# A two-layer graph attention kernel: the place of a head's ratio exponential, of one mask word operation, and of the weight splits in the stage between the layers

## The chip, the core and the metric

The kernel runs on one core of one Trainium2 chip. The metric is device time in microseconds (us), the median over runs. The engines are called as the profile calls them: PE is TensorE (PEld its weight loads), DVE is VectorE, ACT is ScalarE, POOL is GpSimd, and SP issues the transfers. An instruction of one engine waits on semaphores that instructions of the others raise; each engine works its own list in order.

## What is computed

Two attention layers over a graph of 2048 nodes with 512 features, each behind a layer norm and added to its input. Cut to what matters:

```python
h = relu(layernorm(x))
# layer 0: 16 heads of 32
seq = (h @ W_seq).reshape(N, 16, 32)
scores = leaky_relu(s1[:, :, None] + s2[:, None, :], 0.2)   # s1, s2: seq against a1, a2
attn = softmax(scores + (1 - adj) * MASK)
x = x + elu(concat(attn @ seq) @ W_out + b_out)
# layer 1: 8 heads of 64, the same attention, then elu and four dense layers
h = relu(layernorm(x))
Wh = h @ W[head]; e = leaky_relu(e_src[:, None] + e_dst[None, :], 0.2)
enc = elu(softmax(where(adj > 0, e, NEG)) @ Wh)
x = x + mlp(enc)
```

## The kernel before

The leaky relu has two branches, and exp of a sum is a product, so no score matrix is made. For each head every key tile (128 keys) is compared with all queries: a byte per pair says which branch holds. With the adjacency mask this gives two 0/1 matrices, `t_buf` and `u_buf`, in eight bits, and PE multiplies them with the values, weighted by the key's factor of either branch and split into three bf16 parts (`parts`). Per query the second sum is then scaled by a ratio of exponentials (`ratio`) and added to the first, and the whole is divided by its last column.

The program is five blocks, one after another; a block begins when every engine has ended the one before.

`first_transform` (before 93 us in the profile) makes values, scores and mask. `attention` for layer 0 (93 to 515 us) has 16 heads of one unit each; a unit is 8 chunks of 2 key tiles. `middle` (515 to 643 us) does the output product, elu, residual, layer norm and the products of layer 1, node tile by node tile. `attention` for layer 1 (643 to 1018 us) has 8 heads of two units (halves of the queries), a unit being 4 chunks of 4 key tiles. `mlp` ends it.

In `attention`, per chunk: ACT compares most key tiles (line 269), DVE some (line 362; in layer 0 tiles 3, 7 and 15 of each head). In the very first unit DVE also compares the tiles in `first_dve_tiles`: (1, 5) in layer 0, (2, 3, 6) in layer 1. DVE then masks the chunk (`masks`, line 385) and makes `u_buf` (`rest`, line 396 or 399; in layer 0 chunk 0 has none, as `m_chunks` is (0,)). DVE's order is written out in `head`: masks(c), compare(c+1), rest(c), then whatever `SPLIT_AT` and `CUTS` put there (`split_first`, the value splits of lines 168, 298 and 305). The results of a unit stay in PSUM; `drain` (line 418) sums them at chunk 1 of the next unit, group by group, and PE's first products of that next unit wait for it (`group_free`). `take_ratio` (line 238) makes `ratio` on ACT from `zr`, which DVE has ready only behind chunk 1 of the first unit (lines 509 and 512); ACT calls it after its compares of chunk 2. DVE waits for it before the second head. `keep_warm` (line 657) multiplies the identity with itself; its result goes nowhere.

In `middle`, step s of PE's loop turns tile s of the layer's output (line 1334, waits for DVE's `a_rest` of the tile before), multiplies tile s-1 with W_out (lines 46 to 48), turns the normalised tile s-3 (line 1355) and multiplies tile s-4 with the next layer's weights (lines 683 to 686). Each matrix goes in two parts: ACT takes the high part, DVE the rest. ACT's and DVE's loops have matching steps: `a_part`/`a_rest` for tile s, `normal` (tile s-2, waits for POOL's `rstd`), `add_bias` (line 1226, waits for the product), `exp_of`, `h_rest`, and `residual` (lines 1230, 1234 and the layer norm's statistics). The splits of layer 1's weights (`w`, and `wa` for the scores) stand at s = 1: on ACT behind `exp_of(0)` (lines 1189, 1191), on DVE behind `residual(0)` (`split_w`, lines 1273, 1276). The second half of layer 0's last head is summed from PSUM by `sum_last` (line 1248) at s = 2 and finished by `scale_last` at s = 3 to 6; PE needs it for tile 8.

Of the kernel before, what the change touches and what calls it, by code (L numbers as in the profile page):

```python
# [4 lines left out]
fp32 = mybir.dt.float32  # L5
# [21 lines left out]
S2 = 16  # L27
# [24 lines left out]
def attention(nc, tag, H, D, UNITS, m_chunks, dve_tiles, first_dve_tiles, mask, v, sc, small, g, s_rows, s1_rows, t_buf, u_buf, s1,  # L52
# [118 lines left out]
    with nc.Block() as block:  # L171
# [57 lines left out]
        def _(act):  # L229
# [15 lines left out]
            def unit(m, b, half, first=False):  # L245
# [13 lines left out]
                for c in range(NC):  # L259

                    if c < NC - 1:
                        act.wait_ge(chunk_done, (NC - 1) * u + c + 1)
                    else:
                        act.wait_ge(group_done, NG * u + NG)
                    for jt in range(CH * c, CH * (c + 1)):
                        if jt not in act_tiles[b] or (first_unit and jt in first_dve_tiles):
                            continue

                        act.activation(t_buf[:, half, jt, :].bitcast(i8), s1[:, b, half * QN:(half + 1) * QN],  # L269
                                       ACT.Sign if mean is not None else ACT.Identity, bias=shift[:, 0, b, jt:jt + 1],  # L270
                                       scale=-1.0 if mean is not None else BIG
                                       ).then_inc(first_compared if first_unit else act_compared, 1)
                    if mean is not None and half == 1 and c == 0 and (b or not first):
                        exp_output(2 * m + b - 1)
                    if first_unit and c == 2:
                        take_ratio()
# [14 lines left out]
        def _(dve):  # L291
# [189 lines left out]
            def head(m, b, first=False, last=False):  # L481
# [5 lines left out]
                for n in range(CHUNKS):  # L487
# [7 lines left out]
                    masks(m, b, half, c)  # L495

                    if c < NC - 1:
                        compare(m, b, half, c + 1)
                    elif half == UNITS - 1 and ND and after:
                        take_shift(*head_after)  # L500
                    if before and n == 2:
                        normalise(*head_before, steps=(1,))
                    elif n == 3 and mean is None and last and b:
                        normalise(*head_before, steps=(3,))
                    rest(m, b, half, c)
                    if first_unit and CH * (c + 1) in CUTS[1:-1]:
# [53 lines left out]
        def _(pe):  # L560
# [76 lines left out]
            if mean is None:  # L637
                pe.wait_ge(group_free, NG * H + 1)
                keep_warm(nc, ps[:, 0, :], ident, 16)

# [410 lines left out]
def middle(nc, tag, x_dram, x2_dram, v, out_w, out_parts, out_b, w, wa, sums, ratio, w_parts, a_parts, z, e, xs, xn, h_parts, stats,  # L1051
# [43 lines left out]
    with nc.Block() as block:  # L1095
# [41 lines left out]
        def _(act):  # L1137
# [37 lines left out]
            for k in range(KT):  # L1175
                act.activation(out_parts[0][:, k, :], out_w[:, k, :], ACT.Copy).then_inc(out_high, 1)
                if k == 0:
                    a_part(0)
            act.wait_ge(const, 1)
            for s in range(1, NT + 4):  # L1180
# [4 lines left out]
                if s - 1 < NT:  # L1185
                    exp_of(s - 1)
                if s == 1:
                    for k in range(KT):
                        act.activation(w_parts[0][:, k, :, 0:QF], w[:, k, :].rearrange("p (q f) -> p q f", q=2),
                                       ACT.Copy).then_inc(w_high, 1)  # L1190
                    act.activation(w_parts[0][:, :, :, QF:WQ], wa[:, :].rearrange("p (k q c) -> p k q c", q=2, c=S2),
                                   ACT.Copy).then_inc(wa_high, 1)
                if s >= 4:
# [9 lines left out]
        def _(dve):  # L1203
# [64 lines left out]

            def split_w():

                for k in range(KT):
                    dve.wait_ge(w_high, k + 1)
                    nc.vector.tensor_tensor(w_parts[1][:, k, :, 0:QF], w[:, k, :].rearrange("p (q f) -> p q f", q=2),
                                            w_parts[0][:, k, :, 0:QF].bitcast(fp32), ALU.subtract).then_inc(w_low, 1)
                dve.wait_ge(wa_high, 1)
                nc.vector.tensor_tensor(w_parts[1][:, :, :, QF:WQ],
                                        wa[:, :].rearrange("p (k q c) -> p k q c", q=2, c=S2),
                                        w_parts[0][:, :, :, QF:WQ].bitcast(fp32), ALU.subtract).then_inc(w_low, 1)
# [3 lines left out]
            for k in range(KT):  # L1282
# [3 lines left out]
                if k == 0:  # L1286
                    a_rest(0)
            dve.wait_ge(const, 2)
            for s in range(1, NT + 3):
                if s < NT:  # L1290
                    a_rest(s)
                if 2 <= s < NT + 2:
                    normal(s - 2)
                if s - 1 < NT:
                    add_bias(s - 1)
                if s >= 3:
                    h_rest(s - 3)
                if 3 <= s < 7:
                    scale_last(s - 3)
                if s - 1 < NT:  # L1300
                    residual(s - 1)
                if s == 1:
                    split_w()
                if s == 2:
                    sum_last()
            dve.wait_ge(rows_out, 4)
# [7 lines left out]
        def _(pe):  # L1314
# [12 lines left out]
            for s in range(NT + 4):  # L1327
# [19 lines left out]
                if s == 0:  # L1347
                    keep_warm(nc, ps[:, 1, :], ident, 20)
                if 3 <= s < NT + 3:
# [243 lines left out]
def build(nc, x, adj_t, w_seq, wt_seq, a_0, w_out, b_out, w_1, wt_1, a_1, w_14, w_23, b4, out):  # L1593
    with ExitStack() as ctx:
# [60 lines left out]
        with ExitStack() as part:  # L1655
# [6 lines left out]
                        (w[:, :, :], w_1.rearrange("(k p) f -> p k f", p=P))]  # L1662
            attend(0, "a0", 16, 32, 1, (0,), ((3, 7, 15), (3, 7, 15)), (1, 5), v0, prefetch=prefetch,
                   prefetch_late=[(out_b, b_out.partition_broadcast(P))],
# [56 lines left out]
```

## Time and profile before

| | us |
|---|---|
| median of 3 runs | 1099.45 (1099.19 to 1102.37) |
| profiled execution, its own time | 1099.81 |
| its span, first to last instruction | 1097.8 |
| busy: PE / DVE / ACT / POOL | 1055.2 / 939.4 / 801.8 / 86.3 |
| layer 0's attention, PE's first product to the next block's start | 99.73 to 514.9 |
| middle stage | 514.9 to 643 |
| layer 1's attention, PE's first product to the next block's start | 650.46 to 1018.1 |

The page gives shares over the whole span. To see what an edit is worth one reads the timeline of each engine in the stretch that the edit touches: an item is a run of like instructions with its start, its length, and in brackets how long the engine stood idle before it and who ended that.

### The profile page before, as it was taken

The page shows a single profiled execution, that of the slowest core. Times are in us where ns is not written, and L with a number is a line of the kernel's source. Part 1 is how long each engine was busy: PE and PEld are TensorE (multiplying, and loading weights), DVE is VectorE, ACT ScalarE, POOL GpSimd, SP SyncE. Part 2 cuts the span into 40 slices and gives each one's busy share as a digit, 9 for nine tenths or more (in the row PEclk, how much of TensorE's full clock was granted, in tenths as well). Part 3 has the DMA queues.
Part 4 walks back from the last instruction along what each step waited for, and adds up shares of the span by engine and source line. Part 5 has one row for each costly group of instructions (what it writes and reads, how often), then busy time and mean ns, then how long its engine had stood idle before and what let it go on. Part 6 is the DMA issues. An engine that isn't in the chain of part 4 may idle for free. (4 is left out here: it accounts for less than half of the span.)

```text
span 1097.8 us, 32163 instructions
## 1 busy us (share of the span) xinstructions
PE 1055.2 (96%) x14176; PEld 1024.4 (93%) x14176; DVE 939.4 (86%) x1116; ACT 801.8 (73%) x734; POOL 86.3 (8%) x108
## 2 busy tenths in 40 slices
PE   8998999999999999999799979999999999999797
PEld 8888999999999999999699979999999999999685
DVE  4867999999999999996887758898898898986666
ACT  3665999999999999992333359696786967862553
POOL 1100011111111111100022310000000000000000
PEclk8998999999999999999999999999999999999999
DMA  9844111111111111101222110010101101000412
GB/s 355 317 174 159 43 41 42 41 41 41 41 49 67 45 41 41 41 2 32 69 85 78 58 42 11 29 40 1 40 4 37 39 2 39 20 21 20 153 58 96
DMA packets 20799, 70.19 MB, mean 64 GB/s; under 512 B 1856, under 2 KB 2496, under 8 KB 15680
## 3 DMA queue, kind: packets, MB, share of 16 engines
q1 hardware_dynamic: 20000, 67.12, 16.9%
q8 instruction: 112, 1.84, 0.7%
q10 hardware_dynamic: 672, 1.11, 0.3%
q14 instruction: 15, 0.12, 0.0%
HBM read 59.64 MB, written 8.59 MB: 62 GB/s over the span
## 5 line engine op out<-in xcount | busy, mean ns | idle before, releaser
L624 PE MATMUL ps<-a0parts,a0t_buf 128*128 128x99 bf16 (+1 forms) x4096 | 402.2, 213 | 5.1 <-DVE sums L418 2.1
L269 ACT ACTIVATE a0t_buf<-s,a0shift 128x2048 int8<-128x2048 f32 x206 | 391.9, 1989 | 2.7 <-ACT a0shift L252 2.5
L624 PEld LDWEIGHTS ps<-a0parts,a0t_buf 128*128 128x128 fp8e4 x4096 | 379.1, 96 | 7.4 <-issue 7.4
L624 PE MATMUL ps<-a1parts,a1t_buf 128*128 128x195 bf16 x2048 | 362.0, 250 | 3.8 <-issue 3.8
L625 PE MATMUL ps<-a1parts,a1u_buf 128*128 128x195 bf16 x2048 | 362.0, 249 | 0.0
L625 PE MATMUL ps<-a0parts,a0u_buf 128*128 128x99 bf16 x3584 | 332.4, 207 | 0.0
L625 PEld LDWEIGHTS ps<-a0parts,a0u_buf 128*128 128x128 fp8e4 x3584 | 329.9, 96 | 0.0
L269 ACT ACTIVATE a1t_buf<-s,a1shift 128x1024 int8<-128x1024 f32 x253 | 264.7, 1135 | 1.3 <-ACT a1shift L255 1.2
L624 PEld LDWEIGHTS ps<-a1parts,a1t_buf 128*128 128x128 fp8e4 x2048 | 197.0, 96 | 4.1 <-issue 4.1
L625 PEld LDWEIGHTS ps<-a1parts,a1u_buf 128*128 128x128 fp8e4 x2048 | 196.8, 96 | 0.0
L385 DVE TENSOR_TENSOR a0t_buf<-a0t_buf,mask 128x2048 uint16<-128x2048 uint16 x128 | 155.3, 1214 | 1.6 <-ACT a0t_buf L269 0.6
L418 DVE TENSOR_REDUCE sums<-ps 128x264 f32<-128x792 f32 (+1 forms) x94 | 113.8, 1249 | 39.4 <-PE ps L625 39.2
L385 DVE TENSOR_TENSOR a1t_buf<-a1t_buf,mask 128x2048 uint16<-128x2048 uint16 x64 | 78.1, 1220 | 4.1 <-ACT a1t_buf L269 3.2
L399 DVE TENSOR_TENSOR a1u_buf<-a1t_buf,mask 128x2048 uint16<-128x2048 uint16 x64 | 78.3, 1224 | 1.9
L396 DVE TENSOR_SCALAR a0u_buf<-a0t_buf 128x2048 uint16<-128x2048 uint16 x112 | 77.5, 692 | 2.2
L625 PE MATMUL ps<-a0parts,mask 128*128 128x99 bf16 x512 | 70.9, 207 | 0.0
L243 ACT ACTIVATE sums<-sums 128x1024 f32<-128x1024 f32 (+1 forms) x8 | 8.1, 1007 | 79.2 <-DVE sums L464 79.2
L362 DVE TENSOR_SCALAR a0t_buf<-s,a0shift 128x2048 uint8<-128x2048 f32 x50 | 64.0, 1281 | 0.0
L625 PEld LDWEIGHTS ps<-a0parts,mask 128*128 128x128 fp8e4 x512 | 48.9, 95 | 0.0
L1467 ACT ACTIVATE p_o<-ps,s 128x512 f32<-128x512 f32 (+1 forms) x40 | 24.9, 687 | 24.6 <-PE ps L48 24.6
L657 PE MATMUL ps<-ident 128*128 128x128 f32 x244 | 35.6, 311 | 6.5 <-PEq L171 2.4
L657 PEld LDWEIGHTS ps<-ident 128*128 128x128 f32 x244 | 34.2, 226 | 7.2 <-issue 5.6
(191 smaller groups left out, 1348.1 us busy)
## 6 DMA issues: line engine op xcount, KB each, us to landing
s<-s_rows SPq DMA_DIRECT2D x22, 1024.0 KB, 4.8
t_adj<-in_adj_t SPq DMA_DIRECT2D x16, 1024.0 KB, 6.2
t_xs<-in_x SPq DMA_DIRECT2D x16, 256.0 KB, 3.9
m_xs<-in_x SPq DMA_DIRECT2D x16, 256.0 KB, 2.8
x<-m_xs SPq DMA_DIRECT2D x16, 256.0 KB, 2.0
mask<-x SPq DMA_DIRECT2D x4, 1024.0 KB, 9.4
out<-mask SPq DMA_DIRECT2D x8, 512.0 KB, 2.8
t_wt<-in_wt_seq ACTq DMA_DIRECT2D x1, 1024.0 KB, 7.8
```

The costliest lines, as they stand in the source:

```text
L243: act.activation(sums[:, its, D1 + 1:2 * D1], sums[:, its, 0:D], ACT.Exp).then_inc(exp_ready, 1)
L269: act.activation(t_buf[:, half, jt, :].bitcast(i8), s1[:, b, half * QN:(half + 1) * QN], ACT.Sign if mean is not None else ACT.Identity, b ...
L362: nc.vector.tensor_scalar(t_buf[:, half, jt, :], s1[:, b, half * QN:(half + 1) * QN], shift[:, 1, b, jt:jt + 1], *how).then_inc(done, 1)
L385: nc.vector.tensor_tensor(t, t, mk, ALU.bitwise_and).then_inc(t_ready, 1)
L396: nc.vector.tensor_scalar(words(u_buf[:, half, at:at + CH, :]), words(t_buf[:, half, jts, :]), 1, 0x4040, ALU.logical_shift_right, ALU.bit ...
L399: nc.vector.tensor_tensor(words(u_buf[:, half, at:at + CH, :]), words(t_buf[:, half, jts, :]), words(mask[:, jts, half * QN:(half + 1) * QN]),
L418: nc.vector.tensor_reduce(sums_of(b)[:, it:it + 4, :].rearrange("p k (m d) -> p k m d", m=2), psum[:, 4 * g * TW:4 * (g + 1) * TW].rearran ...
L624: nc.tensor.matmul(out_t, t_tile, t_values, start=(jt == 0 and first_in_bank), stop=False)
L625: last = nc.tensor.matmul(psum[:, it * TW + W3:it * TW + 2 * W3], others, moving(b, slice(other_values, other_values + 1)), start=False, s ...
L657: nc.tensor.matmul(to[:, 0:P], ident[:, :], ident[:, :], start=True, stop=True)
L1467: act.activation(to[:, h, :], ps[:, BANK[n][h], :], ACT.Relu, bias=bias).then_inc(high[n], 1)
```

## The change

Layer 0 and layer 1, `attention`: ACT calls `take_ratio` behind the last chunk of the first unit, not behind chunk 2. In the first unit DVE's `rest(0)` comes ahead of `compare(1)`; as layer 0 has no `rest(0)`, this moves something in layer 1 alone. Layer 0's `first_dve_tiles` go from (1, 5) to (1,): ACT compares tile 5 of the first head. The filler at the end of layer 0 goes from 16 products to 6.

`middle`: ACT takes the high parts of `w` and `wa` right behind those of W_out, ahead of `a_part(1)`. DVE takes the low parts of k = 0 to 2 ahead of its loop, and k = 3 and `wa` at s = 1 between `add_bias(0)` and `residual(0)`. `sum_last` moves from the end of s = 2 to s = 1 behind `a_rest(1)`, and `scale_last` one step earlier. The filler in front of PE's step 1 goes from 20 products to 15.

```diff
@@ -272,7 +272,7 @@
                                        ).then_inc(first_compared if first_unit else act_compared, 1)
                     if mean is not None and half == 1 and c == 0 and (b or not first):
                         exp_output(2 * m + b - 1)
-                    if first_unit and c == 2:
+                    if first_unit and c == NC - 1:
                         take_ratio()
                 if first_unit:
                     act.sem_inc(act_compared, len(act_tiles[0]))
@@ -494,6 +494,8 @@
                         compare(m, b, half, 0)
                     masks(m, b, half, c)
 
+                    if first_unit and c == 0:
+                        rest(m, b, half, c)
                     if c < NC - 1:
                         compare(m, b, half, c + 1)
                     elif half == UNITS - 1 and ND and after:
@@ -502,7 +504,8 @@
                         normalise(*head_before, steps=(1,))
                     elif n == 3 and mean is None and last and b:
                         normalise(*head_before, steps=(3,))
-                    rest(m, b, half, c)
+                    if not (first_unit and c == 0):
+                        rest(m, b, half, c)
                     if first_unit and CH * (c + 1) in CUTS[1:-1]:
                         split_first(CUTS.index(CH * (c + 1)))
                     if first_unit and c == 1:
@@ -636,7 +639,7 @@
                         unit(m, b, half)
             if mean is None:
                 pe.wait_ge(group_free, NG * H + 1)
-                keep_warm(nc, ps[:, 0, :], ident, 16)
+                keep_warm(nc, ps[:, 0, :], ident, 6)
 
 
 def layer_norm_stats(nc, dve, x, b, stats, mv, var_eps, sems, t):
@@ -1176,6 +1179,11 @@
                 act.activation(out_parts[0][:, k, :], out_w[:, k, :], ACT.Copy).then_inc(out_high, 1)
                 if k == 0:
                     a_part(0)
+            for k in range(KT):
+                act.activation(w_parts[0][:, k, :, 0:QF], w[:, k, :].rearrange("p (q f) -> p q f", q=2),
+                               ACT.Copy).then_inc(w_high, 1)
+            act.activation(w_parts[0][:, :, :, QF:WQ], wa[:, :].rearrange("p (k q c) -> p k q c", q=2, c=S2),
+                           ACT.Copy).then_inc(wa_high, 1)
             act.wait_ge(const, 1)
             for s in range(1, NT + 4):
                 if s < NT:
@@ -1184,12 +1192,6 @@
                     h_part(s - 3)
                 if s - 1 < NT:
                     exp_of(s - 1)
-                if s == 1:
-                    for k in range(KT):
-                        act.activation(w_parts[0][:, k, :, 0:QF], w[:, k, :].rearrange("p (q f) -> p q f", q=2),
-                                       ACT.Copy).then_inc(w_high, 1)
-                    act.activation(w_parts[0][:, :, :, QF:WQ], wa[:, :].rearrange("p (k q c) -> p k q c", q=2, c=S2),
-                                   ACT.Copy).then_inc(wa_high, 1)
                 if s >= 4:
                     if s >= 8 and s % GROUP == 0:
                         take_rows(s // GROUP - 2)
@@ -1266,12 +1268,14 @@
                                             sums[:, late, d1:d1 + 1].to_broadcast([P, NT // 2, last_d]),
                                             ALU.mult).then_inc(last_half, 1)
 
-            def split_w():
-
-                for k in range(KT):
-                    dve.wait_ge(w_high, k + 1)
-                    nc.vector.tensor_tensor(w_parts[1][:, k, :, 0:QF], w[:, k, :].rearrange("p (q f) -> p q f", q=2),
-                                            w_parts[0][:, k, :, 0:QF].bitcast(fp32), ALU.subtract).then_inc(w_low, 1)
+            def split_w(k):
+
+                dve.wait_ge(w_high, k + 1)
+                nc.vector.tensor_tensor(w_parts[1][:, k, :, 0:QF], w[:, k, :].rearrange("p (q f) -> p q f", q=2),
+                                        w_parts[0][:, k, :, 0:QF].bitcast(fp32), ALU.subtract).then_inc(w_low, 1)
+
+            def split_wa():
+
                 dve.wait_ge(wa_high, 1)
                 nc.vector.tensor_tensor(w_parts[1][:, :, :, QF:WQ],
                                         wa[:, :].rearrange("p (k q c) -> p k q c", q=2, c=S2),
@@ -1285,24 +1289,27 @@
                                         ALU.subtract).then_inc(out_low, 1)
                 if k == 0:
                     a_rest(0)
+            for k in range(KT - 1):
+                split_w(k)
             dve.wait_ge(const, 2)
             for s in range(1, NT + 3):
                 if s < NT:
                     a_rest(s)
+                if s == 1:
+                    sum_last()
                 if 2 <= s < NT + 2:
                     normal(s - 2)
                 if s - 1 < NT:
                     add_bias(s - 1)
                 if s >= 3:
                     h_rest(s - 3)
-                if 3 <= s < 7:
-                    scale_last(s - 3)
+                if 2 <= s < 6:
+                    scale_last(s - 2)
+                if s == 1:
+                    split_w(KT - 1)
+                    split_wa()
                 if s - 1 < NT:
                     residual(s - 1)
-                if s == 1:
-                    split_w()
-                if s == 2:
-                    sum_last()
             dve.wait_ge(rows_out, 4)
             nc.vector.tensor_reduce(top[:, 0:1], s_rows[:, :], AX.X, ALU.max).then_inc(top_ready, 1)
             dve.wait_ge(top_spread, 1)
@@ -1345,7 +1352,7 @@
                                  [(out_parts[0][:, kt, :], out_parts[1][:, kt, :]) for kt in range(KT)]
                                  ).then_inc(summed, 1)
                 if s == 0:
-                    keep_warm(nc, ps[:, 1, :], ident, 20)
+                    keep_warm(nc, ps[:, 1, :], ident, 15)
                 if 3 <= s < NT + 3:
                     t = s - 3
                     pe.wait_ge(xn_ready, t + 1)
@@ -1660,7 +1667,7 @@
             wa = own("wa", [P, KT * SC])
             prefetch = [(out_w[:, :, :], w_out.rearrange("(k p) n -> p k n", p=P)),
                         (w[:, :, :], w_1.rearrange("(k p) f -> p k f", p=P))]
-            attend(0, "a0", 16, 32, 1, (0,), ((3, 7, 15), (3, 7, 15)), (1, 5), v0, prefetch=prefetch,
+            attend(0, "a0", 16, 32, 1, (0,), ((3, 7, 15), (3, 7, 15)), (1,), v0, prefetch=prefetch,
                    prefetch_late=[(out_b, b_out.partition_broadcast(P))],
                    next_scores=([(wt[:, :, :], wt_1.rearrange("(k p) f -> p k f", p=P)),
                                  (a_blk[:, :, :], a_1.rearrange("p (k c) -> p k c", c=SC))], wa))
```

## Rows read from the trace of the kernel before

**Rows 1.** The page's first part: busy us (share of the span) xinstructions, each engine.
```profile
PE 1055.2 (96%) x14176; PEld 1024.4 (93%) x14176; DVE 939.4 (86%) x1116; ACT 801.8 (73%) x734; POOL 86.3 (8%) x108
```

**Rows 2.** Windows view, layer 0's third head: length, busy us (x) of PE, PEld, DVE, ACT, POOL; clock, DMA.
```profile
156.91:182.18 25.27, 25.11 (x512) 24.99 (x513) 24.98 (x30) 25.08 (x15) 3.19 (x4) 1.00 0.13 44
```

**Rows 3.** Timeline of PE, layer 0: start, us, instructions [idle before, releaser].
```profile
131.06 0.25 PE L624 MATMUL ps<-a0parts,a0t_buf 128*128 128x198 bf16 x1 [1.40 <-DVE sums L418]
...
156.91 0.25 PE L624 MATMUL ps<-a0parts,a0t_buf 128*128 128x198 bf16 x1 [0.49 <-DVE sums L418]
```

**Rows 4.** Timeline of DVE, layer 0, first heads.
```profile
101.47 1.23 DVE L385 TENSOR_TENSOR a0t_buf<-a0t_buf,mask 128x2048 uint16<-128x2048 uint16 x1 [0.24 <-DVEq L342]
...
103.81 0.69 DVE L396 TENSOR_SCALAR a0u_buf<-a0t_buf 128x2048 uint16<-128x2048 uint16 x1
...
119.06 1.23 DVE L385 TENSOR_TENSOR a0t_buf<-a0t_buf,mask 128x2048 uint16<-128x2048 uint16 x1 [0.63 <-ACT a0t_buf L269]
...
155.68 3.64 DVE L418 TENSOR_REDUCE sums<-ps 128x264 f32<-128x792 f32 x4
```

**Rows 5.** Timeline of ACT, layer 0, first head.
```profile
105.27 0.51 ACT L238 ACTIVATE ratio<-sums,a0lift 128x256 f32<-128x256 f32 x1 [4.68 <-DVE sums L512]
...
105.68 15.24 ACT L269 ACTIVATE a0t_buf<-s,a0shift 128x2048 int8<-128x2048 f32 x8
```

**Rows 6.** Timeline of PE, end of layer 0 and middle stage.
```profile
510.81 3.80 PE L657 MATMUL ps<-ident 128*128 128x128 f32 x32
...
515.37 4.63 PE L657 MATMUL ps<-ident 128*128 128x128 f32 x40
...
519.84 0.60 PE L1334 MATMUL ps<-ident,v 128*128 128x128 f32 x4
...
530.64 1.12 PE L1334 MATMUL ps<-ident,v 128*128 128x128 f32 x4 [4.26 <-DVE m_a L1206]
...
537.53 0.66 PE L1334 MATMUL ps<-ident,v 128*128 128x128 f32 x4 [1.64 <-DVE m_a L1206]
```

**Rows 7.** Timeline of DVE, first steps of the middle stage.
```profile
514.94 0.06 DVE L1280 MEMSET half<- 128x1 f32 x1 [2.56 <-PEq L171]
...
516.81 1.89 DVE L1284 TENSOR_TENSOR m_out<-n_out_w,m_out 128x512 fp32r<-128x512 f32 x3
...
521.24 0.69 DVE L1206 TENSOR_TENSOR m_a<-ps,m_a 128x512 fp32r<-128x512 f32 x1 [2.55 <-ACT m_a L1144]
...
523.23 0.69 DVE L1226 TENSOR_TENSOR m_z<-ps,s 128x512 f32<-128x512 f32 x1 [1.30 <-PE ps L48]
...
527.30 2.48 DVE L1273 TENSOR_TENSOR m_w<-n_w,m_w 128x512 fp32r<-128x512 f32 x4
...
535.02 1.86 DVE L1248 TENSOR_REDUCE sums<-ps 128x264 f32<-128x792 f32 x2
```

**Rows 8.** Timeline of ACT, first steps of the middle stage.
```profile
516.06 1.66 ACT L1176 ACTIVATE m_out<-n_out_w 128x512 fp32r<-128x512 f32 x3
...
524.58 2.18 ACT L1189 ACTIVATE m_w<-n_w 128x512 fp32r<-128x512 f32 x4
```

**Rows 9.** Timeline of POOL, middle stage.
```profile
527.46 0.95 POOL L1127 TENSOR_TENSOR m_rstd<-m_var_eps,half 128x1 f32<-128x1 f32 x1 [41.65 <-DVE m_var_eps L650]
```

**Rows 10.** Windows view, middle stage, one stretch; columns as in group 2.
```profile
530.00:534.00 4.00, 3.36 (x11) 2.85 (x12) 3.14 (x6) 1.21 (x2) 0.00 (x0) 0.57 0.00 0
```

**Rows 11.** Timeline of PE, layer 1.
```profile
650.46 0.25 PE L624 MATMUL ps<-a1parts,a1t_buf 128*128 128x195 bf16 x1 [2.33 <-issue]
...
674.67 0.25 PE L624 MATMUL ps<-a1parts,a1t_buf 128*128 128x195 bf16 x1 [1.44 <-issue]
```

**Rows 12.** Timeline of DVE, layer 1, first unit.
```profile
647.34 1.22 DVE L385 TENSOR_TENSOR a1t_buf<-a1t_buf,mask 128x2048 uint16<-128x2048 uint16 x1
...
649.13 1.22 DVE L399 TENSOR_TENSOR a1u_buf<-a1t_buf,mask 128x2048 uint16<-128x2048 uint16 x1
```

**Rows 13.** Timeline of ACT, layer 1, first unit.
```profile
657.48 0.40 ACT L238 ACTIVATE ratio<-sums,a1lift 128x128 f32<-128x128 f32 x1 [3.96 <-DVE sums L512]
```

## The prediction, made before the changed kernel was run

> **What bounds the kernel now.** I read the page's first part, then the windows over layer 0's heads, and then, since every edit touches one short stretch, each engine's timeline there. PE is busy 96% of the span and DVE 86% [rows 1]. In layer 0's steady heads the three engines are level: a head takes 25.27 us, in which PE is busy 25.11, DVE 24.98 and ACT 25.08 [rows 2]. DVE sets the pace by a little. It drains the head before in four pieces of 3.64/4 = 0.91 us, the first of them starts at 155.68 and ends at 156.6 [rows 4], and PE starts its next head at 156.91, 0.3 later, idle for 0.49 until then [rows 3]. All fourteen further heads start 0.3 us behind such a first drain, so that what DVE gains in the first head should reach the end of layer 0. In the middle stage PE stands still twice, 4.26 and 1.64 us, both times for DVE's `a_rest`, and from 537.53 on it is filled up to the last node tiles [rows 6]. In layer 1 PE idles before its first unit and 1.44 us before its second [rows 11], and no more until the end of that block. So I price, stage by stage, how much earlier PE comes to where it is filled.
>
> **Layer 0, first head.** Without the compare of tile 5, masks(1) and rest(1) follow each other. Before, they start at 101.47 and 103.81, 2.34 apart [rows 4]; rest(1) needs the end of masks(1), 1.23 long, so it comes 1.25 behind it: 1.09 us saved. ACT compares at 15.24/8 = 1.905 us a tile and stood idle for 4.68 us, from 100.59 to 105.27, for `zr` [rows 5]. With the ratio at the end it goes on: nine more compares (tile 5 among them) end at 100.59 + 9 x 1.905 = 117.7, the ratio takes 0.4, and the second head's compares start near 118.3 and not 121.1 (105.68 + 15.24, and 0.2 for the shift). Is an operand late? Tile 5 is there at 102.5, masks(2) wants it at 104.1; tile 13 at 115.9, masks(6) wants it at 117.3. So DVE's wait of 0.63 for ACT at 119.06 [rows 4] goes too. DVE needs the ratio only ahead of the second head, near 123: 5 us of slack. DVE is then 1.09 + 0.63 = 1.72 us earlier at the first drain. PE has to be there: its first head has small idle stretches for DVE's `rest` and ends about 1.1 earlier, so its idle of 1.40 [rows 3] shrinks to 0.8 and its second head starts at 129.3 and not 131.06. Value 1.7 us. Bounds: 1.1 if only the compare counts, 2.0 if PE also loses some of its 0.49 at the next head. The cover is ACT's lead: if ACT were late, the extra compare would cost up to 1.9.
>
> **End of layer 0.** The filler's 16 products take 3.80 us from 510.81 and end at 514.61, and the next block starts at 514.90 [rows 6]. DVE had ended 2.56 us before 514.94, at 512.38 [rows 7]. Ten products fewer are 10 x 3.80/16 = 2.4 us: PE ends at 512.2, DVE is last at 512.4, and with the same 0.3 the block starts at 512.7. Value 2.2; bounds 2.0 (a slower handover) and 2.4 (all the filler).
>
> **Middle stage**, in the old times, with its start held at 514.9. The filler of 20 takes 4.63; five fewer bring PE's step 1 (519.84 [rows 6]) to 518.7. DVE's low parts of W_out, needed by that product, end at 516.81 + 1.89 = 518.7 [rows 7]. ACT ends its W_out parts at 517.7, and the weights' parts (2.18 + 0.2 [rows 8]) now come first, so that `a_part(1)` starts at 519.9 (PE has it ready at 519.4) and not at 520.5. DVE meanwhile does three of the four splits (0.6 each of the 2.48 [rows 7]) in what was an idle 2.55 us, to 520.4. `a_rest(1)` comes at 520.6 (was 521.24), `sum_last` (1.77 to the next item) at 521.2, `add_bias(0)` at 523.0 (was 523.23 [rows 7]). So the filler's 1.1 us is nearly all lost to `sum_last`: 0.25 is left. The last split and `wa`, 0.8 together, lie in the wait for `exp_of(0)`, which was 0.79 long. From `add_bias(0)` to the end of `residual(0)` took 527.30 - 523.23 = 4.07, so DVE is free at 527.05 and does `a_rest(2)` at once; before, 2.6 us of splits stood ahead of it. `normal(0)` now waits for POOL, whose power took 0.95 from 527.46 [rows 9], 0.25 earlier now: DVE goes on at 528.2, `add_bias(1)` is at 528.65, and `residual(1)` ends 4.07 later at 532.7. There `sum_last` stood before, from 535.02 [rows 7] to 536.8; now `a_rest(3)` follows at 532.7. `scale_last(0)`, 0.35, lies in the wait for the exponential. Before, `a_rest(3)` was at 536.8 and released PE at 537.53; now PE is released at 533.45, **4.1 us** earlier. Is PE there? Its step 3 starts 0.74 behind `a_rest(2)`, at 527.8 (was 530.64), and needs at most the old 5.25 us (from 530.64 to 537.53 - 1.64), to 533.05. And DVE's next `a_rest` (538.0) is again well ahead of PE (540.1), as it was before. Bounds: 2.3 if `normal(0)` and the steps behind it eat `sum_last`'s share, 4.4 if DVE's items pack a little closer.
>
> **The clock in the middle stage.** Between 530 and 534 the granted clock was 0.57 [rows 10], mostly its lower level of 1.2 GHz, after the idle 4.26 us; behind the idle 2.33 before layer 1 [rows 11] and 1.64 at 537.53 it stayed at 2.4. The first idle stretch is now about 2.5 us, the second up to 2.05. A half-speed stretch ahead of 533.45 costs nothing, since DVE is later. One behind it costs half its length: 3.2 us, as this one was, would be 1.6. The Trainium skill, "TensorE: Matmul & The Clock Gate", Part 1, says that an idle PE falls back to half rate, and that the moment floats against the kernel from run to run; by it the stretch may sit where no row here shows it, and the sum would be 8.4 instead of 10. The trace agrees in so far as the 4.26 us cost the clock and 2.33 didn't.
>
> **Layer 1.** `rest(0)` starts at 649.13, 1.79 behind masks(0) at 647.34, with the compare of 0.66 between [rows 12]; without it 1.25 behind. PE's first products wait for it: 0.54 us earlier than 650.46. Behind it DVE is 0.13 later until the end of that unit, and each `u_buf` is still there before PE asks. ACT idled 3.96 us at 657.48 for `zr` [rows 13]; now it does the last four compares there and starts the second unit 3.9 us earlier. DVE's two waits for ACT in that unit, about 1.6 us each, go; DVE reaches the drain at 669.6, before the first group's products are done. The 1.44 us at 674.67 [rows 11] goes whole. Value 0.54 + 1.44 = 2.0; bounds 1.0 and 2.1.
>
> **Sum.** 1.7 + 2.2 + 4.1 + 2.0 = 10.0 us off the profiled execution: span 1097.8 to 1087.8, its time 1099.81 to 1089.8. That execution lies 0.36 above the median of 1099.45, so the median should be near **1089.5**.
>
> **Rivals.** (1) *The lower clock meets the filled part of the middle stage* or another seam: for it, the low duty of steps 1 to 3 and fewer fillers; against, the idle stretches get shorter. 1089.5 + 1.6 = 1091.1.
>
> (2) *Layer 0 keeps nothing*: ACT, busy 25.08 of 25.27, becomes what DVE waits for, as it carries one compare more. Against: it starts the second head 2.7 us earlier. 1089.5 + 1.7 = 1091.2.
>
> (3) *The middle stage gains half*: `sum_last` and the weight parts come ahead of `a_part(1)` and `add_bias(0)` and delay the chain 0 to 1 by what they take off later. It decides from the point where `add_bias(0)` comes later than 523.23 in the old times; with all of `sum_last`'s 1.77 unhidden, 1089.5 + 1.8 = 1091.3.
>
> (4) *No effect that can be told*: what is gained at the first heads is waited for later by PE, which is 96% busy; only the fillers' 2.2 stays: 1097.2. Against: the idle stretches of [rows 3, 6, 11] are PE's own.
>
> (5) *Slower*: with 15 fillers fewer the clock falls in layer 0's seam and stays at 1.2 GHz into the middle stage, where PE is filled for about 100 us. Each us there costs 0.5; it decides from 20 us on, and with 30 us the time is 1089.5 + 15 = 1104.5. The only such stretch of that stage lasted 3.2 us [rows 10], so this is far off.
>
> **How the numbers follow.** Chances: forecast 0.66, (1) 0.12, (2) 0.07, (3) 0.09, (4) 0.04, (5) 0.02. The lower bounds of all four stages together leave 1.1 + 2.0 + 2.3 + 1.0 = 6.4, the upper ones 2.0 + 2.4 + 4.4 + 2.1 = 10.9 us: 1093.0 to 1088.5. Both ends at once are unlikely, but the runs before spread by some us themselves; I take 1087.9 to 1092.3, which holds the forecast and rivals 1 to 3. A measurement of this kernel tells some 0.3% (3.3 us) from nothing: faster by more 0.94, within 0.04, slower by more 0.02.
>
> **What would show it.** Right: the second head's first product at 129.3 with under 1 us of idle; the middle block starting 2.2 us sooner behind PE's last product of layer 0; within that block 18.6 us (was 22.6) from its start to PE's step 4; in layer 1 no idle before the second unit. Wrong: an ACT wait ahead of masks in the second head; `add_bias(0)` later than 8.3 us into the middle block; a clock under 1.0 behind PE's step 4; the drains of layer 0 no longer 0.3 us ahead of PE.

## The result, and the profile after

| | before | after |
|---|---|---|
| median, us | 1096.05 (7 runs, 1094.4 to 1102.37) | 1086.34 (7 runs, 1084.15 to 1092.62) |
| ratio | | 0.9915, 95% interval 0.9895 to 0.9935 |
| profiled execution, its own time | 1099.81 | 1084.15 |
| its span | 1097.8 | 1082.0 |

The kernel is 0.85% faster, 9.7 us between the medians; 10.0 had been worked out. The interval of the ratio reaches from 7.1 to 11.5 us, and the pieces below give 10.6, so that the two numbers lie this close is partly luck. The time itself, 1086.34, lies below the range of 1087.9 to 1092.3. Three of the seven runs of the kernel before are those known ahead (1099.19 to 1102.37); the other four lie at 1094.4 to 1096.05, and the median of all seven is 1096.05 and not 1099.45. So the difference was right within the interval, and the point it was taken off was 3.4 us too high.

The two profiled executions differ by more, 15.8 us of span: the new kernel's is the fastest of its seven runs, the old one's lies above its median. I split both into five pieces with marks that every trace has: DVE's first compare of layer 0 (94.75 before, 91.06 after), the start of the middle block (PE's first turn), the first filler of layer 1, the first filler of the dense layers, and the end of the span.

| piece, us | before | after | difference | worked out |
|---|---|---|---|---|
| up to DVE's first compare of layer 0 | 94.75 | 91.06 | -3.69 | 0 |
| from there to the middle block | 420.15 | 416.09 | -4.06 | -3.9 (1.7 + 2.2) |
| middle block | 128.52 | 124.14 | -4.38 | -4.1 |
| layer 1's block | 374.67 | 372.54 | -2.13 | -2.0 |
| dense layers | 79.71 | 78.17 | -1.54 | 0 |

The three pieces that the change touches give 10.6 us. The two that it doesn't touch give 5.2, and they are what moves from run to run (below).

The page's first part, after:

```profile
PE 1047.3 (97%) x14146; PEld 1017.8 (94%) x14146; DVE 937.7 (87%) x1115; ACT 803.1 (74%) x735; POOL 85.9 (8%) x108
```

Timeline of DVE, layer 0 after, against [rows 4]. It starts 3.69 us earlier in this trace (91.06 for 94.75), so 3.69 has to be added to compare:

```profile
91.06 1.29 DVE L362 TENSOR_SCALAR a0t_buf<-s,a0shift 128x2048 uint8<-128x2048 f32 x1
...
97.78 1.23 DVE L385 TENSOR_TENSOR a0t_buf<-a0t_buf,mask 128x2048 uint16<-128x2048 uint16 x1 [0.24 <-DVEq L342]
...
99.05 0.69 DVE L396 TENSOR_SCALAR a0u_buf<-a0t_buf 128x2048 uint16<-128x2048 uint16 x1
...
113.59 1.22 DVE L385 TENSOR_TENSOR a0t_buf<-a0t_buf,mask 128x2048 uint16<-128x2048 uint16 x1
```

masks(1) and rest(1) are 1.27 apart and were 2.34, and the masks at 113.59 (119.06 before, 117.28 with 3.69 added) have lost their wait of 0.63 for ACT. Timeline of ACT, against [rows 5]: twelve compares in a row and then the ratio, no idle stretch.

```profile
91.11 22.83 ACT L269 ACTIVATE a0t_buf<-s,a0shift 128x2048 int8<-128x2048 f32 x12
...
113.84 0.49 ACT L238 ACTIVATE ratio<-sums,a0lift 128x256 f32<-128x256 f32 x1
```

Timeline of PE, against [rows 3]: the second head starts 125.58 - 91.06 = 34.5 us behind DVE's first compare, before 131.06 - 94.75 = 36.3. The third head again waits for DVE's drain.

```profile
125.58 0.25 PE L627 MATMUL ps<-a0parts,a0t_buf 128*128 128x198 bf16 x1
...
151.43 0.25 PE L627 MATMUL ps<-a0parts,a0t_buf 128*128 128x198 bf16 x1 [0.50 <-DVE sums L418]
```

Timeline of PE, end of layer 0 and middle stage, against [rows 6]. Columns as there.

```profile
507.15 0.63 PE L1341 MATMUL ps<-ident,v 128*128 128x128 f32 x4 [0.34 <-PEq L171]
...
507.62 3.51 PE L660 MATMUL ps<-ident 128*128 128x128 f32 x30
...
510.97 0.60 PE L1341 MATMUL ps<-ident,v 128*128 128x128 f32 x4
...
520.13 0.66 PE L1341 MATMUL ps<-ident,v 128*128 128x128 f32 x4 [2.61 <-DVE m_a L1208]
...
525.42 0.65 PE L1341 MATMUL ps<-ident,v 128*128 128x128 f32 x4 [1.45 <-DVE m_a L1208]
```

Timeline of DVE, middle stage, against [rows 7]:

```profile
507.19 0.06 DVE L1284 MEMSET half<- 128x1 f32 x1 [0.36 <-PEq L171]
...
511.09 1.89 DVE L1274 TENSOR_TENSOR m_w<-n_w,m_w 128x512 fp32r<-128x512 f32 x3
...
512.96 0.69 DVE L1208 TENSOR_TENSOR m_a<-ps,m_a 128x512 fp32r<-128x512 f32 x1
...
513.56 1.86 DVE L1250 TENSOR_REDUCE sums<-ps 128x264 f32<-128x792 f32 x2
...
515.34 0.68 DVE L1228 TENSOR_TENSOR m_z<-ps,s 128x512 f32<-128x512 f32 x1
...
524.69 0.68 DVE L1208 TENSOR_TENSOR m_a<-ps,m_a 128x512 fp32r<-128x512 f32 x1
```

DVE's idle time before the block is 0.36 now (2.56 before). It ends layer 0 at 506.83, and PE its filler at 506.81, so that the two are level, as worked out. In the block, counted from 507.15, `a_rest(1)` is at 5.81, the sum at 6.41, `add_bias(0)` at 8.19 (8.33 before), `a_rest(3)` at 17.54 (21.89), and PE turns tile 4 at 18.27 (22.63). Both idle stretches of PE are shorter, 2.61 and 1.45 for 4.26 and 1.64, and the granted clock stays at 1.00 in this stretch.

Timeline of PE, layer 1 after, against [rows 11]: the first product is 6.50 us into the block (7.04 before). The only idle stretch that is left is the one ahead of it; the 1.44 us before the second unit are gone.

```profile
631.29 6.22 PE L660 MATMUL ps<-ident 128*128 128x128 f32 x40 [1.26 <-PEq L1098]
...
637.79 0.25 PE L627 MATMUL ps<-a1parts,a1t_buf 128*128 128x195 bf16 x1 [0.28 <-issue]
```

The 0.28 is short (2.33 before) mainly because the filler ahead of it took 6.22 us and not 4.70: from 631.05, just ahead of this seam, the clock was at its lower level (0.51 from 631 to 634). That cost nothing. The kernel with layer 1's edits alone had the clock at full speed there, a filler of 4.70, an idle stretch of 1.79, and the same 6.50 and 372.54 us.

### The profile page after: what moved, and what is told of

It is laid out like the page before. It is cut to its first block and busy times, and to the rows that moved or that the text cites. A ratio compares the mean times of both kernels' runs of the same rounds, so it can differ in the third digit from the quotient of the medians.

```text
span 1082.0 us, 32103 instructions
## 1 busy us (share of the span) xinstructions
PE 1047.3 (97%) x14146; PEld 1017.8 (94%) x14146; DVE 937.7 (87%) x1115; ACT 803.1 (74%) x735; POOL 85.9 (8%) x108
## 5 line engine op out<-in xcount | busy, mean ns | idle before, releaser
L298 DVE TENSOR_TENSOR a0parts<-a0parts 128x1056 f32<-128x1056 f32 (+3 forms) x36 | 40.7, 1131 | 0.2
```

The costliest lines, as they stand in the source:

```text
L298: return nc.vector.tensor_tensor(w[:, :, :, c, :], w[:, :, :, c - 1, :], w.bitcast(bf16)[:, :, :, c - 1, 1::2], ALU.subtract)
```

## The experiments

**One part at a time.** Each of the four is the kernel before with one of the change's parts, for layer 0:

```diff
-                    if first_unit and c == 2:
+                    if first_unit and c == (NC - 1 if mean is None else 2):
-  attend(0, "a0", ..., (1, 5), v0, ...)
+  attend(0, "a0", ..., (1,), v0, ...)
```

> Layer 0's two edits alone (ratio behind the last compares of the first head, tile 5 compared by ACT). My theory: DVE sets layer 0's pace, so that what it gains in the first head reaches the end. From DVE's first compare of layer 0 (94.75 before) to the middle block's start (514.90) took 420.15 us; the changed kernel's trace would have 418.4 (1.7 less), with PE's idle before the second head near 0.2 to 0.8 and no wait of DVE for ACT; middle and layer 1 as before (128.5 us from block start to block start, 374.7 us for the next block). Rival, ACT takes over the pace: 420.1 again, with DVE waiting for ACT in the second head. Rival, PE's own first head is the limit: 1.1 less.

for the seam, `keep_warm(nc, ps[:, 0, :], ident, 16)` with 6:

> The 10 products fewer at the end of layer 0, alone. My theory: DVE is last at the block's end, 2.2 us less from PE's last product of layer 0 to the middle block's start (4.1 before, 1.9 then), and everything else as before. Rival, the clock falls for want of the filler: the granted clock under 1.0 within 5 us behind the seam, and PE's step 1 of the middle stage up to 1.6 us later than 4.94 us into the block. Rival, another engine or a transfer holds the block's end: less than 1 us gained.

for the middle stage, all of the change's lines in `middle` (weight parts, sum, finishing steps, filler of 15):

> The middle stage's edits alone (weight parts ahead, sum of the last head ahead, filler 15). My theory: from the block's start to PE's turn of tile 4 (22.6 us before) 4.1 to 4.4 us less, add_bias(0) at about 8.1 us into the block (8.3 before), the gain kept to the block's end (128.5 before, 124.3 then). Rival, the weight parts and the sum delay the chain 0 to 1: add_bias(0) past 8.3 us and half of the gain. Rival, the lower clock falls behind step 4: 1.6 us of the gain lost, seen as a granted clock under 1.0 there.

and for layer 1, `take_ratio` behind chunk 3 there alone, and `rest(0)` ahead of `compare(1)`:

> Layer 1's edits alone (ratio behind the last compares of the first unit, the first word operation ahead of the compare). My theory: PE's first product of layer 1 is 6.5 us into the block (7.04 before), no idle before its second unit (1.44 before), 2.0 us less for the block from its start to the next block's start (374.67 before). Rival, PE's second unit waits for the values' parts or the drain all the same: 0.5 to 1.0 us less.

| kernel | pieces, us: layer 0 / middle / layer 1 | measured time against before, ratio (interval) |
|---|---|---|
| before | 420.15 / 128.52 / 374.67 | |
| layer 0 alone | **418.30** / 128.51 / 374.67 | 0.9981 (0.9964 to 0.9998) |
| seam alone | **417.90** / 128.49 / 374.68 | 0.9987 (0.9970 to 1.0003) |
| middle alone | 420.07 / **124.06** / 374.64 | 0.9943 (0.9924 to 0.9962) |
| layer 1 alone | 420.07 / 128.50 / **372.54** | 0.9979 (0.9960 to 0.9999) |
| all | 416.09 / 124.14 / 372.54 | 0.9915 (0.9895 to 0.9935) |

Each part moves its own piece and no other, and a piece that isn't touched repeats within 0.1 us. The four are worth 1.85, 2.25, 4.46 and 2.13 us, 10.7 together, and the kernel with all of them has 10.6: they add up. The measured ratios can't tell the small parts apart; the pieces of the trace can. In layer 0 the gain of the first head reaches the end whole, fourteen heads later, so DVE does set the pace there, by the 0.2 us a head that [rows 2] shows between the length of a head and PE's busy time. With the shorter filler the clock did not fall at the seam in any of the six traces that have it.

**Which of layer 0's two edits.** The ratio alone, and tile 5 alone:

> Layer 0's ratio behind the last compares of the first head, tile 5 still compared by DVE. My theory: ACT no longer idles 4.68 us in the first head, but DVE gains only its one wait for ACT, 0.63: the stretch from DVE's first compare of layer 0 to the middle block's start is 419.5 us (420.1 before, 418.3 with both edits). Rival, the freed ACT time is what counts: 418.3 with this edit alone.

> Tile 5 of the first head to ACT, ratio still behind chunk 2. My theory: DVE gains 1.1 (masks(1) and rest(1) back to back), and still waits for ACT's tile 13, since ACT, with one compare more but 3 us less idle, has that tile 1.1 earlier as well: 419.0 us for the same stretch, and one wait of 0.6 for ACT. Rival, ACT is overloaded by the compare: 419.5 or more and a wait above 1 us.

These two and the next two kernels were run once each (1100.00, 1094.16, 1086.71 and 1090.29 us), so only their pieces are used. Layer 0's piece is 419.25 with the ratio alone (0.9 less, where 0.6 was expected) and 418.93 with the tile alone (1.2 less). At the third head they give 0.76 and 1.09, together the 1.81 of both in one kernel but for 0.04; the 0.3 by which the whole pieces say more comes behind that head, and is not explained. Timeline of ACT with the ratio alone: eleven compares without a pause, the 4.68 us of idle gone, and most of that gives nothing.

```profile
95.69 20.94 ACT L269 ACTIVATE a0t_buf<-s,a0shift 128x2048 int8<-128x2048 f32 x11
...
116.53 0.49 ACT L238 ACTIVATE ratio<-sums,a0lift 128x256 f32<-128x256 f32 x1
```

Timelines of ACT and of DVE with the tile alone: ACT still waits for `zr`, 1.70 instead of 4.68, and DVE's wait for it is 0.64, as before.

```profile
99.68 0.51 ACT L238 ACTIVATE ratio<-sums,a0lift 128x256 f32<-128x256 f32 x1 [1.70 <-DVE sums L512]
```

```profile
113.47 1.23 DVE L385 TENSOR_TENSOR a0t_buf<-a0t_buf,mask 128x2048 uint16<-128x2048 uint16 x1 [0.64 <-ACT a0t_buf L269]
```

The rival that ACT's freed time alone gives the whole gain is out (0.9 of 1.85), and so is the one that ACT is overloaded by the compare. What counts is the work taken off DVE, and that ACT is early enough not to be waited for.

**The place of the sum.** The changed kernel with the last head's sum at its old place:

```diff
-                if s == 1:
-                    sum_last()
...
-                if 2 <= s < 6:
-                    scale_last(s - 2)
+                if 3 <= s < 7:
+                    scale_last(s - 3)
...
+                if s == 2:
+                    sum_last()
```

> The changed kernel with the last head's sum and its finishing steps back at their old places (end of step 2; steps 3 to 6). My theory: add_bias(0) comes when PE's product is done, 7.2 us into the middle block (8.19 in the changed kernel), but the sum's 1.8 us stand ahead of a_rest(3) again: PE's turn of tile 4 at 19.1 us (18.27 in the changed kernel), the block 0.8 longer than 124.1. Rival, the sum's new place costs as much as it gives (it delays the head of the chain by 1): 18.3 or less.

`add_bias(0)` came at 7.23 and PE's turn of tile 4 at 19.09 us, both as expected: the new place costs 0.96 at the head of the chain and gives back 1.77, net 0.8. But the block is 126.57 long, 2.4 more than in the changed kernel and not 0.8. PE's turn of tile 5 shows why: it is 8.28 us behind that of tile 4, and 6.72 in the changed kernel. Timeline of PE, then the windows over the stretch behind it (length, busy PE, PEld, DVE, ACT, POOL, clock, DMA, GB/s):

```profile
526.51 0.66 PE L1341 MATMUL ps<-ident,v 128*128 128x128 f32 x4 [3.20 <-DVE m_a L1208]
```

```profile
524.00:528.00 4.00, 1.49 (x8) 1.31 (x9) 4.00 (x7) 0.45 (x1) 0.55 (x1) 0.94 0.30 102
...
528.00:531.00 3.00, 3.00 (x9) 2.35 (x8) 2.75 (x8) 0.75 (x2) 0.00 (x0) 0.51 0.12 46
```

PE is filled from 526.51 on, and runs at 1.2 GHz from just before 528 to 531. That is rival (1) of the prediction as it would look: a half-speed stretch behind step 4, for 8.28 - 6.72 = 1.6 us, which is the price put on it. It stands behind an idle stretch of 3.20 us, with one of 1.63 ahead of that; the changed kernel's were 2.61 and 1.45 and the clock held. In the trace of the middle stage alone the lower clock came too (0.53 from 526 to 528), but there in step 3, behind the idle 2.50 us, and the block was 124.06 all the same, as DVE is later there than PE. In no other trace did the clock fall in the filled part of this stage; in two (the changed kernel and the seam alone) it fell just before the stage's end. One trace shows this price, and whether the longer idle stretch brought it on is not shown.

**The filler of the middle stage**, 20 for 15 in the changed kernel:

> The changed kernel with 20 filler products in the middle stage and not 15. My theory: DVE's sum holds add_bias(0) at 8.2 us anyhow, so that PE's 1.1 us later product(0) costs 0.1 to 0.2: PE's turn of tile 4 at 18.4 us and the block 124.3. Rival, PE's product leads the chain: 19.2 us and 125.1.

Neither: PE's turn of tile 4 is at 18.82 us (18.27), the block 124.67 (124.14), so 0.5 and not 0.1 or 1.1. Timeline of DVE there (the block starts at 509.87): `a_rest(1)` now waits 0.52 for ACT, and `add_bias(0)` comes at 8.73.

```profile
516.21 0.69 DVE L1208 TENSOR_TENSOR m_a<-ps,m_a 128x512 fp32r<-128x512 f32 x1 [0.52 <-ACT m_a L1147]
...
518.60 0.68 DVE L1228 TENSOR_TENSOR m_z<-ps,s 128x512 f32<-128x512 f32 x1
```

I had followed the filler only to PE's product. It also stands ahead of PE's turn of tile 1, which ACT's `a_part(1)` and DVE's `a_rest(1)` wait for, and the sum stands behind those. So the five products are worth 0.5 us. Of the middle stage's 4.4 us the sum's place gives 0.8 and the filler 0.5; the 3.1 left fall to the weight parts, which were not run alone.

**A version with the sum in two halves**, on top of the changed kernel:

```diff
-                if s == 1:
-                    sum_last()
+                if s == 1:
+                    sum_last((0,))
...
-                if 2 <= s < 6:
-                    scale_last(s - 2)
+                if s == 2:
+                    sum_last((1,))
+                if 3 <= s < 7:
+                    scale_last(s - 3)
```

> The changed kernel with the last head's sum cut in two: its first half (0.9 us) ahead of add_bias(0), its second in DVE's wait for the exponential of step 2, the finishing steps one step later. My theory: the whole sum delays the chain's head by 1 us in the changed kernel, half of it by 0.1: add_bias(0) at 7.3 us into the middle block (8.19 in the changed kernel), PE's turn of tile 4 at 17.4 us (18.27), the block 0.9 shorter than 124.14; 0.9 us off the changed kernel's time. Rival, another link (POOL's power, PE's step 3) then leads the chain: 0.3 or less gained.

Measured 1084.82 us median of 6, ratio to before 0.9877 (0.9848 to 0.9907). The middle block is 123.28, `add_bias(0)` at 7.31 and the turn of tile 4 at 17.39, 0.9 earlier each. Timeline of DVE (the block starts at 507.46): `add_bias(0)`, and the second half in the former wait for the exponential.

```profile
514.77 0.68 DVE L1228 TENSOR_TENSOR m_z<-ps,s 128x512 f32<-128x512 f32 x1
...
520.05 0.68 DVE L1228 TENSOR_TENSOR m_z<-ps,s 128x512 f32<-128x512 f32 x1
...
520.65 0.97 DVE L1250 TENSOR_REDUCE sums<-ps 128x264 f32<-128x792 f32 x1
```

The piece shows 0.86 us for sure; the intervals of 0.9877 and 0.9915 overlap, so the times alone don't prove it.

**What moves the runs.** The same with seven identity products more at the end of the first block:

```diff
+            pe.wait_ge(v_out, NT - 1)
+            keep_warm(nc, ps[:, 2, :], ident, 2)
             turn_rows(3)
...
             last.then_inc(e_turned, 1)
+            keep_warm(nc, ps[:, 2, :], ident, 2)
             pe.wait_ge(top_ready, 1)
...
             spread(3)
+            keep_warm(nc, ps[:, 2, :], ident, 3)
```

> The same, with seven identity products more in PE's idle stretches at the end of the first block (two behind the last product, two ahead of the turn of the maximum, three at its end). Their results are read by nobody. My theory on the spread between runs: it is time at the clock's lower level in stages that the change doesn't touch, and every trace so far has a stretch of 6.8 us of it at the end of the first block, behind these idle stretches. With PE kept busy this stretch goes: the granted clock is 1.00 there, and the last row product and what hangs on it come 0.8 us earlier; the median falls by about 0.8 against the kernel with the two halves, and PE's 20 products at the start of layer 0 take 4.4 us instead of 5.2 to 6.1, which gains nothing as DVE leads there. Rival, the spread has another source (transfers at the start): clock and times as in the kernel with the two halves.

The clock stretch at that place is gone: windows view, then PE's timeline (last row product, then layer 0's filler of 20).

```profile
90.00:92.00 2.00, 1.25 (x11) 1.09 (x10) 0.42 (x1) 1.09 (x3) 0.99 (x2) 1.00 0.00 0
```

```profile
89.02 1.06 PE L674 MATMUL ps<-sums,ident 128*128 128x128 f32 x8
...
91.49 4.70 PE L660 MATMUL ps<-ident 128*128 128x128 f32 x40 [0.75 <-PEq L757]
```

The row product took 1.06 us (1.92 at the low clock in the trace before, 1.80 in the kernel with the halves), the filler 4.70. But the median is 1085.17 against 1084.82: no gain that can be told, so the 0.8 us expected of the median were not found. In the traces the stretch from the one-column products at the block's end (line 1047) to DVE's first compare is 4.99 us for 5.71 with the halves alone, so 0.7 was gained at that place in the one trace that there is. The mean clock of the six runs did not rise, 0.9952 for 0.9948. The rest of the spread sits elsewhere, and the traces of all twelve kernels show where. The windows view gives the granted clock from 8 to 24 us, a stretch with the same work in every kernel:

| clock from 8 to 24 us | DVE's first compare of layer 0, us |
|---|---|
| 1.00 (2 traces) | 89.90, 90.24 |
| 0.89 (4) | 91.06, 91.41, 91.46, 91.61 |
| 0.79 (3) | 92.44, 92.91, 93.16 |
| 0.79, and 0.83 from 70 to 80 (2) | 93.88, 94.75 |
| 0.68 (1) | 95.64 |

That the clock is the cause can be read off one stretch. From PE's first product behind the transfer of `t_wt` to its first product of `t_w` and `t_h` the work is the same in every kernel and PE has no idle stretch; it takes 6.9 us in the two traces at 1.00, 8.3 at 0.89, 9.9 at 0.79 and 11.5 at 0.68. The last row of the table has a second cause as well: in that trace (the ratio alone) the transfer landed late. Timelines of PE, the ratio alone, then layer 0's edits alone:

```profile
10.47 6.95 PE L1023 MATMUL ps<-t_a_blk,t_wt 128*128 128x32 f32 x32 [2.25 <-DMA t_wt<-in_wt_seq]
```

```profile
8.87 3.76 PE L1023 MATMUL ps<-t_a_blk,t_wt 128*128 128x32 f32 x32 [0.66 <-DMA t_wt<-in_wt_seq]
```

In the ten other traces this product starts at 8.91 to 9.50. The trace on which I predicted has its first compare at 94.75, the last but one. The dense layers do the same: 78.0 to 78.2 us in five traces, 79.4 to 82.5 in seven, which have the lower clock at one or two places of theirs. Windows view of the changed kernel at their start, where the clock is 1.00; the kernel before has 0.50 at the same place, in the last row of the last block of rows further down.

```profile
1004.00:1005.00 1.00, 1.00 (x10) 1.00 (x10) 0.53 (x1) 0.43 (x1) 0.00 (x0) 1.00 0.27 29
```

Over whole runs: the seven runs of the changed kernel have a mean clock of 0.994 at 1084.15 us, 0.992 at 1085.92 to 1086.34, 0.988 at 1089.22 and 0.987 at 1091.92 and 1092.62. From 0.994 to 0.987 is 0.007 x 1085 = 7.6 us of withheld clock for 8.1 us of time on average, so in these seven runs nearly all of it is paid. That doesn't hold for the other kernels. A straight line through the 26 runs of the kernel before gives 0.7 us of time for each us withheld, and its seven runs with a mean clock of 0.989 lie anywhere from 1096.4 to 1100.83: it matters where the clock is withheld.

## Why the prediction was right and wrong

**Right: what each stage gives.** Worked out 1.7, 2.2, 4.1, 2.0; measured, each part alone, 1.85, 2.25, 4.46, 2.13. The step that carried most of it was to ask, stage by stage, when PE comes to where it is filled, and to follow DVE's list item by item to that point. DVE as layer 0's pace was read off the 0.3 us between its first drain and PE's next head, and the part run alone bears it out. At the seam, DVE's idle time of 2.56 us before the block gave the 2.2, and is 0.36 now. In the middle the price list of residual, POOL's power and sum was right to 0.3 us: `normal(0)` came 13.0 us into the block and not 13.3, since POOL's first power took 0.57 us and not 0.95. That is no accident of one trace: it is 0.95 in all six kernels with the old middle stage and 0.57 in all six with the new one. In the old one it ran beside DVE's `split_w`, in the new one beside `a_rest(2)`; whether that is the cause was not tested.

**Right in sign, unimportant in size:** that the sum ahead of `add_bias(0)` eats the filler's gain. It does cost 0.96 us at that place, and half of it ahead costs 0.1.

**Right, but read wrongly later: the filler of the middle stage.** The prediction's step "the filler's 1.1 us is nearly all lost to `sum_last`" is borne out: `add_bias(0)` comes 1.1 us earlier with the sum at its old place (7.23 for 8.33) and 0.14 earlier with it at the new one (0.25 was worked out). What failed is what I made of it for the filler of 20, that the five products could go back for 0.1 us: they cost 0.5, by way of tile 1's turn, which `a_rest(1)` and so the sum wait for.

**Slightly wrong: the price of rival (1).** A clock of 0.57 over 4 us [rows 10] is 3.4 us at half speed and not 3.2, so the price is 1.7 and not 1.6; the one case seen cost 8.28 - 6.72 = 1.56.

**Wrong: the last step, from the sum to the time.** "That execution lies 0.36 above the median of 1099.45, so the median should be near 1089.5" took the median of three runs as a fixed point. Over 26 runs of the kernel before beside the parts it was 1096.56, with runs from 1094.51 to 1102.69; all three runs that I had lay in the upper half. 1096.05 - 10.0 would have been 1086.1. Why my three runs lay high stays open: no clock of theirs is on record, and another chip or hour is not excluded. The profile that I read had a sign that the base can move: the lower clock stood in the windows ahead of layer 0's first product and at the start of the dense layers, where the change does nothing. These rows of its windows view were there to read, two ahead of that product (99.73) and one at the start of the dense layers; the clock is the third number from the end:

```profile
90.00:91.00 1.00, 1.00 (x5) 1.00 (x6) 0.23 (x1) 0.00 (x0) 0.00 (x0) 0.50 0.06 16
...
96.00:97.00 1.00, 1.00 (x8) 1.00 (x7) 0.90 (x5) 1.00 (x2) 0.00 (x0) 0.64 0.37 63
...
1019.00:1020.00 1.00, 1.00 (x7) 1.00 (x7) 1.00 (x2) 0.00 (x0) 0.00 (x0) 0.50 0.46 98
```

I priced the lower clock only as a danger of the changed stretch, and never asked how much of it the base held already. It would not have told me that the base was high: the mean clock of that execution, 0.989, is the mean of the 26 runs. The Trainium skill's page "TensorE: Matmul & The Clock Gate", Part 1, which says that its moment floats against the kernel from run to run, I used for the middle stage alone; it bears on every stage with idle stretches of PE. The traces agree: at the start of the kernel the first fall of the clock comes anywhere from 10.6 to 13.2 us in ten of them, and not at all in two. With the spread that the twelve traces show, 89.90 to 95.64 us ahead of layer 0 and 78.0 to 82.5 in the dense layers, the range should have reached about 4 us further down, to 1084; that is said with hindsight.

**The rivals.** (1), the lower clock: on the filled part it did not come in the changed kernel's trace, and came in the experiment with the late sum at about the price given; at the seam before layer 1 it did come, and cost nothing. (2) is out by the layer 0 part run alone. (3) is out: `add_bias(0)` at 8.19. (4) and (5) are out by the measured ratio.

## What to carry to other kernels

Sum a change's gains by stage, at the point where the leading engine is filled, and check each stage's length in the trace; such lengths repeat within 0.1 us where the whole time moves by 8. When the time itself is asked for, first ask how wide the runs of one kernel spread. The stretches at the lower clock in stages that the change doesn't touch show in one trace that the time can move, and roughly by how much; where a median of three lies in that spread only more runs tell. A filler has to be followed to everything behind it on its engine, the small turn as well as the large product.

## What the runs showed of the hardware

In a kernel whose PE is 96% busy there are 2 to 6 short stretches at the lower clock in a trace, at the start, at block ends, in the middle stage and in the dense layers, and the time of one kernel moves by up to 8.5 us. What such a stretch costs depends on who leads there. At the start, where PE is filled, it is paid (6.9 to 11.5 us for the same work). In the first steps of the middle stage it fell in nine traces and was paid in one, 1.6 us. At the seam before layer 1 it cost nothing. A stretch of it ahead of layer 0 stands in eleven of the twelve traces, behind idle pieces of PE of only 0.6 and 0.7 us with small products between them. In the one trace with seven small products in these gaps it is gone; layer 0's filler of 20 took 4.70 us there, for 6.49 with the halves alone and 7.11 in the changed kernel. That the median didn't follow is left open: six runs a kernel can't show 0.8 us in a spread of 6.
